# Last stage of an NNMF convolution block: planes sent from SBUF to the token layout, and matmuls behind the last channel sum

**Profile.** One profiled execution on the slowest core, in us unless ns is written; L12 is line 12 of the kernel. 1 busy time (PEld: TensorE's weight loads), 2 busy tenths in 40 slices (PEclk: granted clock), 3 DMA queues, 4 the chain that ended last, 5 costly groups with the idle time before them and its releaser, 6 DMA issues.

```text
span 900.4 us, 17119 instructions; the slowest of 8 cores (893.6 to 900.4 us)
## 1 busy us (share of the span) xinstructions
PE 863.2 (96%) x6566; PEld 421.1 (47%) x6566; DVE 680.5 (76%) x1321; ACT 562.1 (62%) x1061; POOL 493.6 (55%) x521
## 2 busy tenths in 40 slices
PE   9899999999999999999999999999999999999678
PEld 5434544544554454454455455445445544544234
DVE  5977877977887797787788779779778877977631
ACT  2756756856766675685576567568567756855252
POOL 4346655756665575565666567557566656754000
PEclk9999999999999999999999999999999999999799
DMA  4032212311311221131121122123112212211242
GB/s 117 16 100 66 57 41 51 74 35 40 74 48 45 55 65 39 45 74 39 38 71 48 44 57 60 40 49 74 39 41 69 53 39 57 65 39 45 74 153 77
DMA packets 58001, 52.11 MB, mean 58 GB/s; under 512 B 15456, under 2 KB 57536, under 8 KB 57792
## 3 DMA queue, kind: packets, MB, share of 16 engines
q1 hardware_dynamic: 51696, 48.67, 21.3%
q10 hardware_dynamic: 6224, 2.36, 1.1%
HBM read 6.63 MB, written 4.42 MB: 12 GB/s over the span
## 4 chain that ended last, share of the span: by engine, by line
PE 71%; DVE 11%; DMA 6%; ACT 5%; POOL 4%; issue 2%; SPq 1%; DVEq 0%; POOLq 0%
PE ps L503 35%; PE ps L462 27%; DMA h_odd<-h_even 4%; PE ps L448 3%; DVE h L983 3%; PE ps L512 2%; DVE h L966 2%; POOL h_even L408 2%; DVE ps L980 1%; POOL usum L403 1%; DVE ps L979 1%; POOL xseed L392 1%; PE ps L632 1%; PE ps L617 1%; DVE h_odd L993 1%
## 5 line engine op out<-in xcount | busy, mean ns | idle before, releaser
L503 PE MATMUL ps<-r_even,wt_c 128*64 128x392 f32 x1200 | 406.9, 494 | 5.0 <-ACT r_odd L721 3.9
L503 PE MATMUL ps<-r_odd,wt_c 128*64 128x392 f32 x1200 | 407.0, 494 | 0.0
L462 PE MATMUL ps<-h_odd,wt_t 128*64 128x392 f16 (+1 forms) x1728 | 322.8, 344 | 8.6 <-DMA h_odd<-h_even 8.4
L462 PE MATMUL ps<-h_even,wt_t 128*64 128x392 f16 (+1 forms) x1728 | 322.8, 344 | 0.0
L503 PEld LDWEIGHTS ps<-r_even,wt_c 128*64 128x64 f32 x1200 | 161.1, 136 | 217.3 <-issue 195.3
L392 POOL TENSOR_TENSOR xseed<-xn,seed 128x448 f32<-128x448 f32 (+1 forms) x200 | 214.1, 1087 | 74.8 <-ACT seed L711 62.1
L462 PEld LDWEIGHTS ps<-h_odd,wt_t 128*64 128x64 f16 x1728 | 185.2, 109 | 139.7 <-DMA h_odd<-h_even 22.3
L408 POOL TENSOR_TENSOR h_even<-h,h_even 128x392 f16<-128x392 f32 x192 | 167.8, 889 | 62.3 <-ACT h_even L731 61.7
L966 DVE SCALAR_TENSOR_TENSOR h<-ps,h 128x392 f32<-128x392 f32 x192 | 106.0, 562 | 107.4 <-PE ps L503 107.1
L462 PEld LDWEIGHTS ps<-h_even,wt_t 128*64 128x64 f16 x1728 | 185.2, 109 | 1.2
L503 PEld LDWEIGHTS ps<-r_odd,wt_c 128*64 128x64 f32 x1200 | 161.1, 136 | 11.0 <-issue 11.0
(11 more groups left out here) (84 smaller groups left out, 590.1 us busy)
## 6 DMA issues: line engine op xcount, KB each, us to landing
h_odd<-h_even SPq DMA_DIRECT2D x288, 52.5 KB, 2.0
r_odd<-r_even SPq DMA_DIRECT2D x100, 101.5 KB, 2.1
r_odd<-r_even SPq DMA_DIRECT2D x100, 87.0 KB, 2.2
h_odd<-h_even SPq DMA_DIRECT2D x48, 105.0 KB, 2.3
x_res<-in_x_phases_dram SPq DMA_DIRECT2D x1, 1568.0 KB, 9.0
y_scratch<-h SPq DMA_DIRECT2D x2, 784.0 KB, 7.9
n_scratch<-xn SPq DMA_DIRECT2D x2, 784.0 KB, 5.5
m_n<-n_scratch SPq DMA_DIRECT2D x8, 147.0 KB
```

The source lines that it names most:

```text
L462: last = pe.matmul(dst[tile:tile + 64], wt_t[:, w_part, g, kx, :, :] .rearrange("p a b -> p (a b)"), src[:, g, h_part, a:e, col:col + W], ...
L503: last = pe.matmul(dst[tile:tile + 64], wt_c[:, g, kx, :, :].rearrange("p a b -> p (a b)"), src[:, g, a:e, kx:kx + W], start=kx == 0, stop ...
```

**Starting point.**

| | before |
|---|---|
| median of 3 runs | 904.26 us |
| profiled execution, its own time | 902.85 us |
| its span on the slowest core (core 7) | 900.4 us |
| spans of the 8 cores | 893.6 to 900.4 us |
| TensorE busy (matmul) | 863.2 us, 96% |
| VectorE / ScalarE / GpSimd busy | 680.5 / 562.1 / 493.6 us |
| mean granted TensorE clock, core 7 | 0.991 |
| last three of 40 slices, TensorE busy (tenths) | 6, 7, 8 |
| small SBUF-to-SBUF transfer, `h_odd<-h_even`, 52.5 KB | 2.0 us from issue to landing |

**Computes.**

```python
x_norm = layernorm_cf(x, ln1_w, ln1_b)             # x: (8, 96, 56, 56)
x = x + nnmf_conv2d(relu(x_norm), w_nnmf)          # 25 iterations, 4 groups, 3x3
xl = transpose(x, (0, 2, 3, 1))
n = layernorm_last(xl, ln2_w, ln2_b)               # over the 96 channels
xl = xl + gelu(n @ w1 + b1) @ w2 + b2              # 96 -> 384 -> 96
return transpose(xl, (0, 3, 1, 2))

# inside nnmf_conv2d, each iteration:
recon = conv_transpose2d(h, w); h = h * conv2d(x / (recon + EPS), w)
h = h / (h.sum(channels) + EPS)
```

**Patch.** The DRAM copy of n is dropped. For each strip, `gather` issues 16 transfers straight from `xn` to `m_n`, one for each j and g, of 24 partitions with 1,568 bytes each; a tile's semaphore then reaches 16 x 4. The store and the loads of y keep their DRAM copy and stand in the same order around it. TensorE gets 38 matmuls of the constant `negones` (128 columns) into PSUM bank 0, between the channel sum of strip B and `y_mean(B)`; nothing reads them.

```diff
+        TAIL_WARM_UP = 38
...
+            def gather(s):
+                sp.wait_ge(affine_done, (LN_Y + s + 1) * GROUPS)
+                for j in range(4):
+                    for g in range(GROUPS):
+                        sp.dma_start(m_n[CG * g:CG * (g + 1), j, H_CUT[s] * W:H_CUT[s + 1] * W],
+                                     n_plane(s, g)[Q * j:Q * j + CG].rearrange("c k w -> c (k w)"))\
+                            .then_inc(m_n_in[s][j], 16)
...
             for s in range(STRIPS):
                 store(h, y_dram, s, y_ready, (s + 1) * GROUPS, y_stored)
-                store(n_planes, n_dram, s, affine_done, (LN_Y + s + 1) * GROUPS, n_stored)
-                for j in range(4):
-                    load(m_n, n_dram, s, j, n_stored, m_n_in)
+                gather(s)
                 for j in range(4):
                     load(m_y, y_dram, s, j, y_stored, m_y_in)
...
             channel_sum(LAST, B)
+            warm(TAIL_WARM_UP)
             y_mean(B)
             variance(LN_Y, B, h_size(B))
...
             def hidden(t):
-                pe.wait_ge(m_n_in[t // 4][t % 4], 16)
+                pe.wait_ge(m_n_in[t // 4][t % 4], 16 * GROUPS)
```

More of the change, by code:

```diff
@@ L58, in build_nnmf_block @@
     y_dram = nc.dram_tensor("y_scratch", (128, GROUPS, SLOTS * W), f32, kind="Internal").ap()
-    n_dram = nc.dram_tensor("n_scratch", (128, GROUPS, SLOTS * W), f32, kind="Internal").ap()
     out_q = out.rearrange("c (k j) w -> j c k w", j=4)
@@ L240, in build_nnmf_block @@
         y_stored = [sem("y_stored_a"), sem("y_stored_b")]
-        n_stored = [sem("n_stored_a"), sem("n_stored_b")]
         m_n_in = [[sem(f"m_n_in_{s}{j}") for j in range(4)] for s in "ab"]
```

**Estimate beforehand.** The prediction took strip B's normalised planes' trip through DRAM to bound the end: 3.73 us idle plus 1.94 us slow tile give 5.7 us, about 5.5 us net with the constant matmuls, hence 898.6 us, range 895.4 to 902.2 us.

**After the run.** New time over old: 0.9924, so faster.

The changed kernel takes 896.75 us (median of 6 runs, 896.56 to 897.25) against 904.26 us of the kernel before beside it; the ratio is 0.9924 with a 95% interval of 0.9912 to 0.9935. In a later measurement the same kernel stood at 0.9945 (0.9932 to 0.9958), 895.96 us against 901.57 us. Disturbed runs, in which one die has a lower clock, are left out of these ratios and of all times given here.

The account below looks back on a forecast made before the run.

Parts of the forecast that it names:

- The detour of n sets the end: Last stage: strip B's normalised planes take an 11.4 us round trip through DRAM; replacing it gains nearly all of about 5.5 us.
- The wait also costs the clock, 1.94 us: Strip B's first hidden tile, after TensorE idles 3.73 us, takes 3.92 us against 1.98 us later; the extra 1.94 us goes.
- The first tile lands at about 871 us: Strip B's first tile: four issues in 3.01 us plus 2.0 us landing, some 2 us before TensorE wants it at 873.4 us.
- its way to the other side: Sixteen transfers a strip hold the sync queue, y of strip B comes late: about 907 us; chance of slower 0.06.
- 38 constant matmuls take 9 to 10 us: Ahead of the sums of y: they overrun the 7.35 us pause by about 2 us; net 0.8 us gained to 1 us lost.
- Sixteen issues take about 12 us: Sync queue: loads of y behind the transfers start near 878 us; tile 4 is projected near 881 us, so it just fits.
- the 5.5 us of the sum: Whole change: net gain of about 5.5 us, nearly all from the transfers, with the constant matmuls' sum and loss nearly cancelling.

**Why the prediction was right, and where a step missed.**

The main cause: strip B's normalised planes reach TensorE's layout sooner. Before, their store to DRAM and the load back kept the first tile away until TensorE had been idle for 1.8 to 4.9 us, and the granted clock fell to the 1.2 GHz level behind that wait. With the direct transfers alone, without the constant matmuls, the last stage went from 55.02 to 50.02 us (mean of eight cores) and the kernel from 902.02 to 896.32 us; with the constant matmuls alone it stayed at 902.36 us.

- **The detour of n sets the end, and its removal is worth about 5.5 us.** Right in cause and nearly in size. The first tile of strip B starts 2.72 us sooner after the centring (21.58 to 18.86 us), and from there to the end it takes 1.86 us less (20.02 to 18.16 us), 4.6 us together. The forecast took the wait of one core, 3.73 us, where the mean of the eight is 3.3 us. How much of the detour was the trip through DRAM itself was not tested: in the kernel before, strip A's store of n landed in 3.9 to 4.4 us, strip B's, issued while the store of y was still in flight, in 5.3 to 7.6 us.

- **The wait also costs the clock, 1.94 us.** Right; the runs show 1.9 us in the mean, 1.7 to 1.8 us on seven cores and 3.1 us on one. With 14 constant matmuls put into the wait of the kernel before and nothing else changed, first tile to end took 18.10 instead of 20.02 us. The forecast's 1.94 us sets a tile's whole duration, 3.92 us, against the 1.98 us from one tile to the next; against the 2.14 us that a tile takes at full clock it would have been 1.78 us. The fall can be read in the windows of the kernel before (from:to us, length, busy time of TensorE's matmuls and weight loads, VectorE, ScalarE and GpSimd, granted clock, DMA share, GB/s), on its slowest core:

```profile
873.00:877.00 4.00, 0.41 (x2) 0.00 (x0) 0.62 (x1) 0.01 (x1) 0.00 (x0) 1.00 0.31 73
877.00:879.00 2.00, 1.87 (x4) 1.08 (x5) 0.00 (x0) 0.00 (x0) 0.00 (x0) 0.64 0.27 94
879.00:881.00 2.00, 2.00 (x5) 1.00 (x4) 0.00 (x0) 0.00 (x0) 0.00 (x0) 0.51 0.28 98
```

  TensorE is busy for 0.41 us of four, and the granted clock then goes to 0.64 and then 0.51, the 1.2 GHz level, under the first tile. The Trainium skill (TensorE: Matmul & The Clock Gate, section "HAM oscillation — how this bites in real kernels") describes a wait for a transfer between groups of matmuls after which the next group starts slow; the kernel before agrees, with 20.02 us from first tile to end against 18.10 us where the wait was filled.

- **The first tile lands at about 871 us, 2 us before TensorE wants it, so the wait goes altogether.** This step failed. It took the landing of a small transfer, 2.0 us, as if nothing else were under way. On the slowest core the tile landed at 873.67 us, 6.27 us after its last transfer was issued (5.4 to 6.8 us on the eight cores), and six of the eight still waited 0.28 to 1.44 us. Ahead of the 16 transfers on the same queue stood the store of strip B's y. That y was ready at 851.72 us, but the sync queue was held by the issue of strip A's 16 transfers and loads; the store went out at 863.30 us and landed 9.5 us later, at 872.8 us, and on every core the tile landed 0.7 to 1.0 us behind it. The forecast counted the time that sixteen issues take for the loads of y behind them, but not for this store; only its way to the other side named a late store, and gave it no term in the sum. With the store issued from ScalarE's queue as soon as y was ready, it landed in 4.4 us, no core waited, and the stage fell by 0.87 us to 49.16 us. The tile's last transfer still took 3.7 to 4.4 us, so the 2.0 us were too few without the store as well; why is open. The Trainium skill (DMA: Bandwidth & Descriptors, section "Queues, rings and completion order") states that each DMA engine consumes the descriptors of one queue in ring order; the 0.7 to 1.0 us between the two landings agrees, though the run changed the store's moment along with its queue.

- **38 constant matmuls take 9 to 10 us, overrun the pause by 2 us, and sum and loss nearly cancel.** The net is right and the way to it is not. They took 8.75 us and put off the sums of y by 1.3 us (from 8.18 to 9.44 us after the last two matmul pairs of the channel sum start); the sums then took 2.85 us on every core instead of 4.18 to 5.50 us. So they did win 0.43 us at the centring of strip B. It was given back behind it: the first tile lands 31.8 us after the channel sum starts with the matmuls and 31.7 us without them (means). With the matmuls TensorE could start it after 31.1 us, as the run with the earlier store of y shows, and waits; without them, by the same 18.1 us from centring to tile, it comes after 31.2 to 32.5 us, and six of the eight cores show no wait. Either way the tile starts after 31.9 us.

- **Sixteen issues take about 12 us, the loads of y start near 878 us, and this just fits.** The times are right: 12.3 to 13.8 us of issue, and the loads at 879.19 us. The fit is not: VectorE waited for y of strip B's first tile until 883.41 us, 1.5 us after that tile was projected (881.88 us). It cost nothing, as the projected tiles have two banks, and TensorE went on at 1.98 us a step.

- **The time.** The stage gave 5.0 us, 0.5 us less than the 5.5 us of the sum (the forecast of 898.6 us is 5.7 us below 904.26 us). The first medians are 7.5 us apart, those of the later measurement 5.6 us (901.57 to 895.96 us). No trace shows what makes the first pair larger, so how near the time came to the forecast is partly luck.

**What to carry to other kernels.**

A wait on a transfer ahead of matmuls has two prices, the idle time and the slow matmuls behind it, and both are read in the rows next to each other; here 2.7 and 1.9 us. Before a shorter transfer is counted as hidden, look at what stands ahead of it on its queue, and at what the new issues push back: here 16 issues held back a 784 KB store by 5 us, and that store added 1.9 us to transfers that otherwise took 4.0 us to land. Constant matmuls in a pause gained nothing here where the next wait ended on a transfer that came no sooner for them (902.36 against 902.02 us), and 1.9 us of the stage where they stood in the wait right ahead of the matmuls that slowed.

**What the runs showed of the hardware that was not expected.**

- The clock doesn't follow from the length of the wait alone. In the kernel before with the 38 matmuls added, one core waited 3.35 us and kept its clock (1.00 granted from 871 to 885 us): its first tile took 2.24 us and first tile to end 18.16 us. Its timeline of TensorE:

```profile
874.34 2.24 PE L619 MATMUL ps<-m_n,w_sb 96*128 96x392 f32 x6 [3.35 <-DMA m_n<-n_scratch]
876.41 2.14 PE L634 MATMUL ps<-m_hid,w_sb 128*96 128x392 f32 x6
```

  The same core of the kernel before waited 3.38 us, its tile took 2.98 us, and first tile to end 19.86 us. Another core of the kernel before waited only 1.84 us, and its granted clock was 0.50 from 878 to 881 us.

- The same 784 KB store of strip B's y to DRAM took 9.2 to 10.2 us in the changed kernel and 11.8 to 12.8 us in the kernel before, both on SyncE's queue, and 4.4 us when it was issued 11 us earlier from ScalarE's. Strip A's store of the same size took 3.94 to 4.40 us on SyncE's queue in both kernels, so it isn't the queue by itself; which of the transfers around it slows strip B's is open.

- A transfer of 24 partitions (36.8 KB) cost the issuing queue about 0.77 us (12.3 us for 16), no less than one of 96 partitions and 147 KB (2.6 to 3.1 us for four).
